# Attention rounds: the subtraction of the maxima on GpSimd, its bound on ScalarE, value spreading shared by both

## The chip, the cores and the metric

The kernel is one program on one core of a Trainium2 chip. The metric is its device time in microseconds (us); the time of before is the median of three runs. The engines are named as the profile names them: PE (TensorE), PEld (its weight loads), DVE (VectorE), ACT (ScalarE), POOL (GpSimd) and SP, which here only starts transfers.

## The reference, cut to what matters

The whole reference is two transformer-like layers over `x` of 4 x 1024 x 256 (a gated recurrence, a second recurrent layer, differential attention with an MLP, a mixture of experts). Only the differential attention is touched. Its input is handled as 8 sequences of 512 rows, and attention is taken *between heads* of one row, not between rows:

```
q = (x @ Wq.T) -> (n, 2H, D) * D ** -0.5        # 32 half-heads of D = 8
k = (x @ Wk.T) -> (n, 2H, D)
v = (x @ Wv.T) -> (n, H, 2 D)                   # 16 heads of 16
att = softmax(nan_to_num(q k^T), axis=-1)       # 32 x 32 for each row
att2 = att[first kind] - lam * att[second kind] # 16 x 16
out = rmsnorm(att2 @ v) * (1 - LAMBDA_INIT) @ Wo.T + bo
```

## The kernel before, in words

`program` runs the stages one behind the other, with a barrier between them: `gru`, `ffn`, then `attention` and `mlp` for each of two halves (`h` = 0, 1) of the rows, then `moe`. `attention(c, h, own)` has one block with a hand-written order for each engine and semaphores between them; no scheduler moves anything. It first projects and transposes (PSUM banks of `work`, taken out by ACT and DVE in `empty`), then runs 16 *rounds* (`GB`), each with 128 rows' softmaxes on 128 partitions, and then normalises the outputs and multiplies by `w_o`.

A round `i` handles this chain, for tiles of 128 x 1024 (4*G8 = 32 groups of NH = 32 scores for each partition):

- SP copies the keys into the block-diagonal `Kbd` by four DMAs (`spread_k`); ACT scales eight groups of the queries into `Qs` (`take_q`, L1160).
- PE: `scores` (L1282), 32 products on quarters of the array, into four banks `SC`, which have no second buffer.
- DVE: `clamp` (L1408) and `lower` (L1414) bring `SC` into `T` and free it; then the maxima of the groups, `top` (L1416) and `mx` (L1418); then `T = min(T, FMAX) - mx` (L1420).
- ACT: `exponent` (L1164) in place. DVE: `sums`, the sum (L1428) and its reciprocal (L1430).
- POOL: `normalize` (L1109) multiplies by the reciprocal into `PN`, and `spread_v` (L1117) spreads the values, 128 x 256, over the eight column blocks of the block-diagonal `Vbd`, 128 x 2048, by a mask.
- PE: `combine` (L1295), then `weigh` (L1315) against `Vbd`, then `turn_o` (L1304), a transpose. ACT takes each product out of PSUM: `take_att`, `take_pv`, `take_o` (all L1141).

`T`, `Vbd`, `PN`, `Z`, `Kbd`, `Qs` have two buffers each. POOL's loop is `normalize(i)`, then a wait for `t_ready(i + 1)`, which the subtraction on DVE gives, then `spread_v(i + 1)`:

```
for i in range(GB):
    normalize(i, i % 2)
    if 2 <= i + 1 < GB:
        pool.wait_ge(t_ready, upto(i + 1))
        spread_v(i + 1, (i + 1) % 2)
```

DVE's loop puts the sums of the round before between `clamp` and `lower`.

Of the kernel before, what the change touches and what calls it, by code (L numbers as in the profile page):

```python
# [11 lines left out]
ALU = mybir.AluOpType  # L12
# [933 lines left out]
def attention(c, h, own):  # L946
# [8 lines left out]
    AREA = TH * DM  # L955
# [25 lines left out]
    Qs = c.sb("Qs", [P, 2, G8, NH], ctx=own)  # L981
    Vbd = c.sb("Vbd", [P, 2, TH, P], ctx=own)
    T = c.sb("T", [P, 2, 4 * G8, NH], ctx=own)
    top = c.sb("top", [P, 4 * G8, 2], ctx=own)
    mx = c.sb("mx", [P, 4 * G8], ctx=own)
# [49 lines left out]
    with nc.Block() as block:  # L1035

        def empty(n, copy):

            bank = work[:, n % 6, :]
            if n < V0:  # L1040
                q, j = ((QT, n - HD0) if n < HD0 + 8 else (KT, n - HD0 - 8))
                return copy(q[:, :, 4 * j:4 * j + 4].rearrange("p g n -> p n g"),
                            bank.rearrange("p (n g) -> p n g", n=4))
# [35 lines left out]
        def _(pool):  # L1079
# [24 lines left out]
            def normalize(i, s):  # L1104
# [19 lines left out]
            for i in range(GB):  # L1124
                normalize(i, i % 2)
                if 2 <= i + 1 < GB:
                    pool.wait_ge(t_ready, upto(i + 1))
                    spread_v(i + 1, (i + 1) % 2)

        @block.scalar  # L1130
        def _(act):
# [10 lines left out]

            for b in range(B):
# [5 lines left out]
            for n in range(HD0, O0):  # L1149
                if by_act[n]:  # L1150
                    act.wait_ge(full, h * JOBS + n + 1)
                    empty(n, copy).then_inc(empty_a, 1)

            def take_q(i, s):
                if i >= 2:
                    act.wait_ge(s_ready, upto(i - 2))
                else:
                    act.wait_ge(empty_a, h * ACTS + emptied(HD0 + 6))
                    act.wait_ge(empty_d, h * DVES + emptied(HD0 + 7))
                act.activation(Qs[:, s], QT[:, i * G8:(i + 1) * G8, :], ACT.Copy, scale=float(D_ ** -0.5)).then_inc(q_ready, 1)  # L1160

            def exponent(i, s):
                act.wait_ge(t_ready, upto(i))
                act.activation(T[:, s], T[:, s], ACT.Exp).then_inc(e_ready, 1)  # L1164

# [56 lines left out]
        def _(pe):  # L1222
# [136 lines left out]
        def _(dve):  # L1359
# [35 lines left out]
            for n in range(8):  # L1395
                layernorm(n)
            for n in range(HD0, O0):
                if not by_act[n]:
                    dve.wait_ge(full, h * JOBS + n + 1)
                    empty(n, dve.tensor_copy).then_inc(empty_d, 1)  # L1400

            def clamp(i, s):

                dve.wait_ge(s_ready, upto(i))
                if i >= 2:
                    dve.wait_ge(norm_ready, upto(i - 2))
                flat = T[:, s].rearrange("p (r g) n -> p r (g n)", r=4)
                dve.tensor_scalar(flat, SC, 0.0, -FMAX, ALU.min, ALU.max).then_inc(clamped, 1)  # L1408

            def lower(i, s):  # L1410

                flat = T[:, s].rearrange("p (r g) n -> p r (g n)", r=4)
# [3 lines left out]
                dve.tensor_reduce(top[:, :, 0], T[:, s], AX.X, ALU.max).then_inc(top_ready, 1)  # L1416
# [904 lines left out]
```

## Time and profile before

| | before |
|---|---|
| time, median of 3 runs | 1422.9 us (1421.48 to 1424.42) |
| time of the profiled execution | 1424.01 us |
| its span | 1422.2 us |
| PE busy | 1089.9 us (77%) |
| DVE busy | 864.0 us (61%) |
| ACT busy | 568.1 us (40%) |
| POOL busy | 388.9 us (27%) |
| sum, POOL `spread_v` L1117 | 32 instructions, 117.4 us |
| sum, POOL `normalize` L1109 | 32 instructions, 61.2 us |

Busy times are sums over the whole span, in which the stages with other limits lie too. The first half's rounds begin in the profile at 489.3 us, the second half's at 843.8 us.

### The profile page before, as it was taken

What the parts mean: (1) busy time and instruction counts of PE and PEld (TensorE: products, weight loads), DVE (VectorE), ACT (ScalarE), POOL (GpSimd) and SP (SyncE); (2) the same over time, 40 slices, a digit from 0 to 9 for tenths busy, and PEclk for the clock granted to TensorE, in tenths of its full rate; (3) what the DMA queues carried; (4) which work ended last, traced back from release to release, by engine and by line L of the source; (5) the groups of instructions that cost most, each with busy time, mean ns of one, the idle gap of its engine ahead of it and who ended that gap; (6) DMA issues with size and microseconds to landing.
All of it is one profiled execution on the core that took longest, in us unless ns stands there. A gap on an engine that the chain in (4) does not pass through costs nothing. (4 is left out here: it accounts for less than half of the span.)

```text
span 1422.2 us, 23468 instructions
## 1 busy us (share of the span) xinstructions
PE 1089.9 (77%) x9343; PEld 892.4 (63%) x9344; DVE 864.0 (61%) x1458; ACT 568.1 (40%) x934; POOL 388.9 (27%) x291
## 2 busy tenths in 40 slices
PE   6979988979937766566994776666799575999970
PEld 5658878979913755455993375555699474666640
DVE  6677736476485599845547569984654763222217
ACT  6556504335224434334552443433555331333320
POOL 1000001040144268800102326880100211444422
PEclk9999997999969979988997898998899656999995
DMA  7040011000000000001000000000100840111117
GB/s 256 2 125 1 1 44 50 1 0 2 1 0 0 14 20 24 10 0 64 1 1 1 0 16 21 21 10 1 63 1 1 287 157 15 59 59 59 57 40 236
DMA packets 44344, 61.18 MB, mean 43 GB/s; under 512 B 5380, under 2 KB 36884, under 8 KB 43988
## 3 DMA queue, kind: packets, MB, share of 16 engines
q1 hardware_dynamic: 39160, 45.39, 9.7%
q0 software_dynamic: 3744, 10.23, 2.3%
q10 hardware_dynamic: 1344, 4.19, 0.8%
q8 instruction: 70, 1.15, 0.3%
q14 instruction: 26, 0.21, 0.0%
HBM read 42.07 MB, written 13.53 MB: 39 GB/s over the span
## 5 line engine op out<-in xcount | busy, mean ns | idle before, releaser
L1141 ACT COPY at_area<-at_work 128x512 f32<-128x512 f32 (+1 forms) x144 | 98.7, 733 | 95.5 <-PE at_work L1241 42.0
L1117 POOL TENSOR_TENSOR at_Vbd<-at_area,maskV 128x2048 f32<-128x2048 f32 x32 | 117.4, 3672 | 34.1 <-DVE at_T L1420 34.1
L52 DVE TENSOR_TENSOR ml_rT<-ml_r_in,ml_rT 128x512 fp32r<-128x512 f32 x64 | 44.2, 691 | 89.9 <-ACT ml_r_in L1553 89.7
L1282 PE MATMUL at_work<-at_Kbd,at_Qs 32*32 32x128 f32 x2048 | 50.5, 306 | 55.0 <-DVE at_T L1414 51.4
L2187 DVE TENSOR_TENSOR moe_a<-moe_up,moe_b 128x512 f32<-128x512 f32 x39 | 27.0, 692 | 102.8 <-PE moe_up L2123 102.8
L1282 PEld LDWEIGHTS at_work<-at_Kbd,at_Qs 32*32 32x32 f32 x2048 | 40.4, 114 | 63.8 <-issue 60.3
L1164 ACT ACTIVATE at_T<-at_T 128x1024 f32<-128x1024 f32 x32 | 33.8, 1057 | 112.2 <-DVE at_T L1420 112.2
L1552 ACT ACTIVATE ml_rT<-ml_f,cols 128x512 fp32r<-128x512 f32 x64 | 44.3, 692 | 85.3 <-PE ml_f L47 85.3
L2123 PE MATMUL moe_up<-moe_w,moe_hsT 128*128 x156 | 77.6, 621 | 0.4 <-issue 0.4
L2142 PEld LDWEIGHTS moe_dn<-moe_w,moe_aT 128*128 128x128 f32 x312 | 59.2, 190 | 25.2 <-issue 19.2
L2142 PE MATMUL moe_dn<-moe_w,moe_aT 128*128 x312 | 73.8, 379 | 0.8 <-ACT moe_aT L2165 0.8
L1241 PE MATMUL at_work<-w_qk,at_area 128*128 128x512 f32 x128 | 66.5, 679 | 9.6 <-ACT at_area L1137 9.6
L45 PE MATMUL ml_f<-ml_w,ml_rT 128*128 128x256 f32 x256 | 71.7, 280 | 0.0
L46 PE MATMUL ml_f<-ml_w,ml_rT 128*128 128x256 f32 x256 | 71.1, 278 | 0.0
L47 PE MATMUL ml_f<-ml_w,ml_rT 128*128 128x256 f32 x256 | 71.0, 277 | 0.0
L2095 POOL DMA_INDIRECT y_dram<-moe_ys,moe_token_out x39 | 38.5, 988 | 100.1 <-DVE moe_ys L2196 100.1
L1109 POOL TENSOR_TENSOR at_area<-at_T,at_Z 128x1024 f32<-128x1024 f32 x32 | 61.2, 1912 | 17.1 <-DVE at_Z L1430 17.1
L45 PE MATMUL ffn_gp<-ffn_hT,ffn_w 128*128 128x256 f32 x192 | 56.5, 294 | 10.4 <-DVE ffn_hT L52 10.4
L45 PE MATMUL ml_f<-ml_hT,ml_w 128*128 128x512 f32 x128 | 51.9, 405 | 9.2 <-DVE ml_hT L52 9.2
L2161 ACT ACTIVATE moe_a<-moe_a 128x512 f32<-128x512 f32 x39 | 24.5, 629 | 84.4 <-DVE moe_a L2187 84.4
L46 PE MATMUL ffn_gp<-ffn_hT,ffn_w 128*128 128x256 f32 x192 | 55.6, 290 | 0.0
L47 PE MATMUL ffn_gp<-ffn_hT,ffn_w 128*128 128x256 f32 x192 | 55.5, 289 | 0.0
(318 smaller groups left out, 3222.5 us busy)
## 6 DMA issues: line engine op xcount, KB each, us to landing
moe_w<-in_moe_w SPq DMA_DIRECT2D x16, 512.0 KB, 10.6
at_Kbd<-at_area SPq DMA_DIRECT2D x128, 32.0 KB, 1.8
ml_w_in<-in_w SPq DMA_DIRECT2D x4, 1024.0 KB, 6.7
h_dram<-moe_hrow SPq DMA_DIRECT2D x8, 512.0 KB, 7.7
moe_y<-y_dram SPq DMA_DIRECT2D x4, 1024.0 KB, 9.6
out<-X SPq DMA_DIRECT2D x8, 512.0 KB, 2.9
X<-in_x SPq DMA_DIRECT2D x6, 512.0 KB, 9.6
rows<-mod_rows_dram SPq DMA_DIRECT2D x1, 3072.0 KB, 10.5
```

Of the source, the lines that this page charges most:

```text
L45: pe.matmul(out, lhs[0], rhs[0], start=start, stop=False)
L46: pe.matmul(out, lhs[0], rhs[1], start=False, stop=False)
L47: return pe.matmul(out, lhs[1], rhs[0], start=False, stop=stop)
L52: return eng.tensor_tensor(low, x, high.bitcast(F32), ALU.subtract)
L1109: pool.tensor_tensor(PN[:, s].rearrange("p k n a -> p n k a"), T[:, s].rearrange("p n (k a) -> p n k a", k=2), Z[:, s].unsqueeze(2).unsque ...
L1117: pool.tensor_tensor(Vbd[:, s].rearrange("p t (G d) -> p t G d", d=DV), VT[:, i, :, :].unsqueeze(2).broadcast_to([P, TH, G8, DV]), c.maskV ...
L1141: return act.copy(out, in_)
L1241: last = pe.matmul(work[:, n % 6, :], tok[:, k, t, b, :], c.w_qk[:, k, :], start=(k == 0), stop=(k == KD - 1))
L1282: last = pe.matmul(SC[NH * j:NH * (j + 1), q, g2 * P:(g2 + 1) * P], Qs[rows, s, g, :], Kbd[rows, s, :, g, :], start=True, stop=True)
L1552: act.activation(rT[:, n % RING, 0, :], f1[:, n % 2, :], ACT.Relu, bias=c.cols[:, col:col + 1])
L2123: last = pe.matmul(up[:, j % 2, :], hsT[:, j % 2, k, :], w1[:, bass.ds(e, 1), k, :], start=(k == 0), stop=(k == KD - 1))
L2142: last = pe.matmul(dn[:, j % 2, 0:DM], aT[:, j % 2, m, :], w2[:, bass.ds(e, 1), m, :], start=(m == 0), stop=(m == HM // P - 1))
```

## The change

It touches nothing but the rounds and the two copies that feed them.

- The subtraction leaves DVE. POOL computes `mx - T` in place (`below_top`, L1108), ACT bounds it by a Relu (L1169) and takes `exp(-x)` (L1171). `mx` gets two buffers, `T` three.
- `Qs` and `take_q` go. The factor D^-0.5 is applied where the transposed queries leave PSUM (`scaled`, in place of a plain copy); PE reads `QT` itself.
- `spread_v` is divided: POOL spreads column blocks 4 to 7 (L1125), ACT blocks 0 to 3, by four ACTIVATEs with the mask's column as scale (L1178).
- POOL no longer waits for `t_ready`; its loop is `below_top(i)`, `normalize(i - 1)`, `spread_v(i)`. DVE's loop is `clamp(j)`, `lower(j)`, `sums(j - 1)`. On PE `combine`, `weigh` and `turn_o` come one round later.

```diff
+            def below_top(i):
+                pool.wait_ge(mx_ready, upto(i))
+                pool.tensor_tensor(T[:, i % 3], mx[:, i % 2].unsqueeze(2).broadcast_to([P, 4 * G8, NH]), T[:, i % 3],
+                                   ALU.subtract).then_inc(t_ready, 1)
...
             spread_v(0, 0)
             spread_v(1, 1)
-            for i in range(GB):
-                normalize(i, i % 2)
-                if 2 <= i + 1 < GB:
-                    pool.wait_ge(t_ready, upto(i + 1))
-                    spread_v(i + 1, (i + 1) % 2)
+            for i in range(GB + 1):
+                if i < GB:
+                    below_top(i)
+                if i:
+                    normalize(i - 1)
+                if 2 <= i < GB:
+                    spread_v(i, i % 2)
...
+            def exponent(i):
+                act.wait_ge(t_ready, upto(i))
+                act.activation(T[:, i % 3], T[:, i % 3], ACT.Relu).then_inc(bounded, 1)
+                act.wait_ge(bounded, upto(i))
+                act.activation(T[:, i % 3], T[:, i % 3], ACT.Exp, scale=-1.0).then_inc(e_ready, 1)
+
+            def spread_v(i, s):
+
+                if i >= 2:
+                    act.wait_ge(pv_ready, upto(i - 2))
+                for G in range(BY_ACT):
+                    last = act.activation(Vbd[:, s, :, G * DV:(G + 1) * DV], VT[:, i, :, :], ACT.Copy,
+                                          scale=c.maskV[:, G:G + 1])
+                last.then_inc(vbd_ready, 1)
...
             for j in range(GB + 3):
-                if 0 <= j - 1 < GB:
-                    exponent(j - 1, (j - 1) % 2)
                 if 0 <= j - 2 < GB:
                     take_att(j - 2, j % 2)
                 if 0 <= j - 3 < GB:
                     take_o(j - 3, (j - 3) % 2)
+                if j < GB:
+                    exponent(j)
                 if 0 <= j - 2 < GB:
                     take_pv(j - 2, j % 2)
-                if j + 2 < GB:
-                    take_q(j + 2, j % 2)
+                if 2 <= j < GB:
+                    spread_v(j, j % 2)
...
-            for j in range(GB + 2):
+            for j in range(GB + 3):
                 if j + 1 < GB:
                     scores(j + 1, (j + 1) % 2)
-                if 0 <= j - 1 < GB:
-                    combine(j - 1, (j - 1) % 2)
                 if 0 <= j - 2 < GB:
-                    turn_o(j - 2, j % 2)
-                if 0 <= j - 1 < GB:
-                    weigh(j - 1, (j - 1) % 2)
+                    combine(j - 2, j % 2)
+                if 0 <= j - 3 < GB:
+                    turn_o(j - 3, (j - 3) % 2)
+                if 0 <= j - 2 < GB:
+                    weigh(j - 2, j % 2)
...
-                dve.tensor_reduce(mx[:], top[:], AX.X, ALU.min).then_inc(mx_ready, 1)
-                dve.wait_ge(mx_ready, upto(i))
-                dve.scalar_tensor_tensor(T[:, s], T[:, s], FMAX, mx[:].unsqueeze(2).broadcast_to([P, 4 * G8, NH]),
-                                         ALU.min, ALU.subtract).then_inc(t_ready, 1)
+                if i >= 2:
+                    dve.wait_ge(t_ready, upto(i - 2))
+                dve.tensor_reduce(mx[:, i % 2], top[:], AX.X, ALU.min).then_inc(mx_ready, 1)
...
             for j in range(GB + 1):
                 if j < GB:
-                    clamp(j, j % 2)
+                    clamp(j)
+                    lower(j)
                 if j:
                     sums(j - 1, (j - 1) % 2)
-                if j < GB:
-                    lower(j, j % 2)
```

POOL in the first rounds of a half, before. The names are output and inputs; `at_area` is `VT` as an input and `PN` or the cleared `attT` as an output.

```order
L1102 MEMSET at_area 128x1024
L1117 TENSOR_TENSOR at_Vbd<-at_area,maskV 128x2048 x2
L1109 TENSOR_TENSOR at_area<-at_T,at_Z 128x32x2x16 x2
L1117 TENSOR_TENSOR at_Vbd<-at_area,maskV 128x2048
L1109 TENSOR_TENSOR at_area<-at_T,at_Z 128x32x2x16
```

The same place after:

```order
L1103 MEMSET at_area 128x1024
L1125 TENSOR_TENSOR at_Vbd<-at_area,maskV 128x16x64 x2
L1108 TENSOR_TENSOR at_T<-at_mx,at_T 128x1024 x2
L1116 TENSOR_TENSOR at_area<-at_T,at_Z 128x32x2x16
L1108 TENSOR_TENSOR at_T<-at_mx,at_T 128x1024
L1116 TENSOR_TENSOR at_area<-at_T,at_Z 128x32x2x16
L1125 TENSOR_TENSOR at_Vbd<-at_area,maskV 128x16x64
```

The spreading is half as wide, and the subtraction stands a round ahead of the multiplication on the same engine: three instructions of 1024 elements a round instead of one of 2048 and one of 1024.

ACT at the same place, from the last copies of the values to the first full round, before (`at_area` is `QT` as the input of `at_Qs`, else `attT`, `O` or `OT`):

```order
L1141 COPY at_area<-at_work 128x4x16x4 x8
L1160 ACTIVATE at_Qs<-at_area 128x256 x3
L1164 ACTIVATE at_T<-at_T 128x1024
L1160 ACTIVATE at_Qs<-at_area 128x256
L1164 ACTIVATE at_T<-at_T 128x1024
L1141 COPY at_area<-at_work 128x16x16
L1141 COPY at_area<-at_work 128x512
```

and after:

```order
L1151 COPY at_area<-at_work 128x4x16x4 x8
L1178 ACTIVATE at_Vbd<-at_area,maskV 128x16x16 x8
L1169 ACTIVATE at_T<-at_T 128x1024
L1171 ACTIVATE at_T<-at_T 128x1024
L1169 ACTIVATE at_T<-at_T 128x1024
L1171 ACTIVATE at_T<-at_T 128x1024
L1151 COPY at_area<-at_work 128x16x16
L1169 ACTIVATE at_T<-at_T 128x1024
L1171 ACTIVATE at_T<-at_T 128x1024
L1151 COPY at_area<-at_work 128x512
L1178 ACTIVATE at_Vbd<-at_area,maskV 128x16x16 x4
```

The scaling of the queries is gone from the rounds, each round has one more pass over `T` and four pieces of the spreading, and the copies out of PSUM follow one round later.

## Rows read from the trace of the kernel before

**Rows 1.** Timeline, POOL, DVE and ACT, one round of the first half

```profile
558.77 3.67 POOL L1117 TENSOR_TENSOR at_Vbd<-at_area,maskV 128x2048 f32<-128x2048 f32 x1 [1.16 <-DVE at_T L1420]
...
561.34 1.16 DVE L1414 SCALAR_TENSOR_TENSOR at_T<-at_work,at_T 128x1024 f32<-128x1024 f32 x1
...
562.39 1.91 POOL L1109 TENSOR_TENSOR at_area<-at_T,at_Z 128x1024 f32<-128x1024 f32 x1
562.53 1.22 DVE L1416 TENSOR_REDUCE at_top<-at_T 128x32 f32<-128x1024 f32 x1
...
563.78 0.22 DVE L1418 TENSOR_REDUCE at_mx<-at_top 128x32 f32<-128x64 f32 x1
564.04 1.35 DVE L1420 SCALAR_TENSOR_TENSOR at_T<-at_T,at_mx 128x1024 f32<-128x1024 f32 x1
...
565.31 1.21 DVE L1408 TENSOR_SCALAR at_T<-at_work 128x1024 f32<-128x1024 f32 x1
565.42 1.06 ACT L1164 ACTIVATE at_T<-at_T 128x1024 f32<-128x1024 f32 x1 [3.24 <-DVE at_T L1420]
565.47 3.68 POOL L1117 TENSOR_TENSOR at_Vbd<-at_area,maskV 128x2048 f32<-128x2048 f32 x1 [1.16 <-DVE at_T L1420]
...
566.51 1.22 DVE L1428 TENSOR_REDUCE at_Z<-at_T 128x32 f32<-128x1024 f32 x1
...
567.77 0.35 DVE L1430 RECIPROCAL at_Z<-at_Z 128x32 f32<-128x32 f32 x1
...
568.04 1.16 DVE L1414 SCALAR_TENSOR_TENSOR at_T<-at_work,at_T 128x1024 f32<-128x1024 f32 x1
```

**Rows 2.** Timeline, PE and ACT's small passes in the same round

```profile
562.64 1.36 PE L1282 MATMUL at_work<-at_Kbd,at_Qs 32*32 32x128 f32 x64 [1.42 <-DVE at_T L1414]
...
564.36 1.20 PE L1295 MATMUL at_tp<-combine,at_area 128*64 128x64 f32 x32 [0.36 <-POOL at_area L1109]
...
565.49 0.66 PE L1304 MATMUL at_work<-ident,at_area 128*128 128x128 f32 x4
...
566.39 0.35 ACT L1141 COPY at_area<-at_tp 128x256 f32<-128x256 f32 x1
...
566.64 0.65 ACT L1141 COPY at_area<-at_work 128x256 f32<-128x256 f32 x1
...
566.84 1.08 PE L1315 MATMUL at_tp<-at_Vbd,at_area 128*32 128x128 f32 x32 [0.69 <-issue]
...
567.98 0.59 ACT L1141 COPY at_area<-at_tp 128x512 f32<-128x512 f32 x1 [0.69 <-PE at_tp L1315]
...
568.46 0.42 ACT L1160 ACTIVATE at_Qs<-at_area 128x256 f32<-128x256 f32 x1
```

**Rows 3.** Timeline, start of the first half's rounds

```profile
490.25 7.28 POOL L1117 TENSOR_TENSOR at_Vbd<-at_area,maskV 128x2048 f32<-128x2048 f32 x2
...
493.41 2.23 PE L1282 MATMUL at_work<-at_Kbd,at_Qs 32*32 32x128 f32 x64 [2.74 <-DVE at_T L1414]
...
494.81 3.80 DVE L1420 SCALAR_TENSOR_TENSOR at_T<-at_T,at_mx 128x1024 f32<-128x1024 f32 x1
```

**Rows 4.** Windows, first half: busy time, then PEclk, DMA share, GB/s

```profile
490.00:500.00 10.00, 2.90 (x96) 2.12 (x86) 9.08 (x7) 1.77 (x3) 7.53 (x3) 0.58 0.09 28
...
520.00:560.00 40.00, 27.95 (x793) 22.91 (x792) 39.18 (x43) 17.02 (x31) 33.03 (x13) 0.91 0.08 23
```

**Rows 5.** Timeline, end of the first half's rounds, last multiplication and last copy

```profile
602.62 1.91 POOL L1109 TENSOR_TENSOR at_area<-at_T,at_Z 128x1024 f32<-128x1024 f32 x1
...
610.07 0.59 ACT L1141 COPY at_area<-at_tp 128x256 f32<-128x256 f32 x1 [0.74 <-PE at_tp L1304]
```

**Rows 6.** Single lines, POOL elsewhere: duration in ns, min/median/max

```profile
L1097 POOL TENSOR_TENSOR l_H<-l_H,bo x8: 2348/2366/2392, 442.9 to 804.3; 128x1024 f32<-128x1024 f32 x8
L671 POOL TENSOR_TENSOR ffn_Y<-ffn_Y,rows x16: 1283/1468/2307, 298.3 to 397.5; 128x512 f32<-128x512 f32 x16
```

**Rows 7.** Timeline, ACT at the start of the second half's rounds

```profile
845.67 1.28 ACT L1164 ACT_TABLE_LOAD   x1
```

More of the change, by code:

```diff
@@ L954, in attention @@
     c.phase = f"at{h}_"
-    AREA = TH * DM
+    AREA, BY_ACT = TH * DM, 4
     area0 = c.sb("area0", [P, AREA], ctx=own)
@@ L980, in attention @@
     Kbd = c.sb("Kbd", [P, 2, 4, G8, NH], ctx=own)
-    Qs = c.sb("Qs", [P, 2, G8, NH], ctx=own)
     Vbd = c.sb("Vbd", [P, 2, TH, P], ctx=own)
-    T = c.sb("T", [P, 2, 4 * G8, NH], ctx=own)
+    T = c.sb("T", [P, 3, 4 * G8, NH], ctx=own)
     top = c.sb("top", [P, 4 * G8, 2], ctx=own)
-    mx = c.sb("mx", [P, 4 * G8], ctx=own)
+    mx = c.sb("mx", [P, 2, 4 * G8], ctx=own)
     Z = c.sb("Z", [P, 2, 4 * G8], ctx=own)
@@ L1035, in attention, with empty @@
     with nc.Block() as block:
-        def empty(n, copy):
+        def empty(n, copy, scaled=None):
             bank = work[:, n % 6, :]
@@ L1041, in empty @@
                 q, j = ((QT, n - HD0) if n < HD0 + 8 else (KT, n - HD0 - 8))
-                return copy(q[:, :, 4 * j:4 * j + 4].rearrange("p g n -> p n g"),
-                            bank.rearrange("p (n g) -> p n g", n=4))
+                return (scaled if q is QT else copy)(q[:, :, 4 * j:4 * j + 4].rearrange("p g n -> p n g"),
+                                                     bank.rearrange("p (n g) -> p n g", n=4))
             if n < VT0:
@@ L1141, in copy, with scaled @@
                 return act.copy(out, in_)
+            def scaled(out, in_):
+                return act.activation(out, in_, ACT.Copy, scale=float(D_ ** -0.5))
             for b in range(B):
@@ L1151, in _ @@
                     act.wait_ge(full, h * JOBS + n + 1)
-                    empty(n, copy).then_inc(empty_a, 1)
-            def take_q(i, s):
-                if i >= 2:
[L1156 to L1164, printed above, removed]
+                    empty(n, copy, scaled).then_inc(empty_a, 1)
+            def exponent(i):
[4 more added lines that the diff above has]
+            def spread_v(i, s):
+                if i >= 2:
+                    act.wait_ge(pv_ready, upto(i - 2))
[3 more added lines that the diff above has]
+                last.then_inc(vbd_ready, 1)
             def take_att(i, s):
@@ L1181, in take_o @@
                      PV[s].rearrange("p (r j a) -> p r j a", r=4, j=4)[:, :, :, 0:H_]).then_inc(o_ready, 1)
+            emptied_wait(act, O0 - 2, h)
+            emptied_wait(act, O0 - 1, h)
             for i in range(2):
-                take_q(i, i)
+                spread_v(i, i)
             act.wait_ge(padded, h + 1)
             for j in range(GB + 3):
-                if 0 <= j - 1 < GB:
-                    exponent(j - 1, (j - 1) % 2)
                 if 0 <= j - 2 < GB:
@@ L1281, in scores @@
                         j, g2 = g // 2, g % 2
-                        last = pe.matmul(SC[NH * j:NH * (j + 1), q, g2 * P:(g2 + 1) * P], Qs[rows, s, g, :],
+                        last = pe.matmul(SC[NH * j:NH * (j + 1), q, g2 * P:(g2 + 1) * P], QT[rows, i * G8 + g, :],
                                          Kbd[rows, s, :, g, :], start=True, stop=True)
@@ L1396, in _, with scaled @@
                 layernorm(n)
+            def scaled(out, in_):
+                return dve.tensor_scalar(out, in_, float(D_ ** -0.5), None, ALU.mult)
             for n in range(HD0, O0):
@@ L1399, in _, with clamp, lower @@
                     dve.wait_ge(full, h * JOBS + n + 1)
-                    empty(n, dve.tensor_copy).then_inc(empty_d, 1)
-            def clamp(i, s):
+                    empty(n, dve.tensor_copy, scaled).then_inc(empty_d, 1)
+            def clamp(i):
                 dve.wait_ge(s_ready, upto(i))
-                if i >= 2:
-                    dve.wait_ge(norm_ready, upto(i - 2))
-                flat = T[:, s].rearrange("p (r g) n -> p r (g n)", r=4)
+                if i >= 3:
+                    dve.wait_ge(norm_ready, upto(i - 3))
+                flat = T[:, i % 3].rearrange("p (r g) n -> p r (g n)", r=4)
                 dve.tensor_scalar(flat, SC, 0.0, -FMAX, ALU.min, ALU.max).then_inc(clamped, 1)
-            def lower(i, s):
-                flat = T[:, s].rearrange("p (r g) n -> p r (g n)", r=4)
+            def lower(i):
+                t = T[:, i % 3]
+                flat = t.rearrange("p (r g) n -> p r (g n)", r=4)
                 dve.wait_ge(clamped, upto(i))
```

25 lines of the change are left out of this document (14 added, 11 removed).

## Prediction

> **What bounds the kernel now.** I read the timeline of the rounds first, since the change touches nothing else. In the middle of a half DVE is never idle: from one `lower` at 561.34 to the next at 568.04 it starts `top`, `mx`, the subtraction, `clamp`, the sum and the reciprocal back to back, 6.70 us a round [rows 1]. The reader is to see a second loop of the same length in the same rows. POOL's spreading starts at 565.47, 0.08 us after the subtraction has ended (564.04 + 1.35 = 565.39). It takes 3.62 us until `normalize` can start (558.77 to 562.39), and that takes 1.91 us, to 564.30. The subtraction had started at 564.04, but ended 1.09 us after `normalize` did. 0.08 + 3.62 + 1.91 + 1.09 = 6.70 us. So the subtraction seems to wait for a running POOL instruction. The start of the half shows it at full size: a subtraction that starts at 494.81, while POOL's two spreadings run from 490.25 to 497.53, lasts 3.80 us and ends at 498.61, again 1.08 us behind POOL [rows 3]. The other DVE instructions keep their 1.16 to 1.22 us with POOL busy beside them [rows 1].
>
> PE has 1.36 + 1.20 + 0.66 + 1.08 = 4.30 us a round [rows 2], ACT 1.06 [rows 1] + 0.35 + 0.65 + 0.59 + 0.42 = 3.07 us [rows 2]. Both wait.
>
> The Trainium skill, "SBUF — State Buffer", section "SBUF: two separate sides", has the rule: a DVE instruction with two SBUF inputs and a GpSimd one that reads SBUF exclude each other for the whole instruction. The trace agrees, with 3.80 us at the start against 1.35 in the middle.
>
> **The change, engine by engine.** *DVE* loses the subtraction, 1.27 us from its start to that of `clamp` (564.04 to 565.31) [rows 1]. 6.70 - 1.27 = 5.43 us stay. `clamp` and `lower` now depend on each other, but so do `lower` and `top` now, with a gap of 0.03 us; I leave it out. What is left on DVE reads PSUM and at most one SBUF tile, like the instructions that POOL did not disturb, so I price the lock at zero. Were the sum or `top` to be caught by it, a round would grow by up to 1.9 us; the rows exclude that.
>
> *POOL* has `below_top`, `normalize`, and half the spreading. From 1.91 us for 1024 elements and 3.67 for 2048 [rows 1] half the spreading costs 1.91. Starts follow 0.05 us ahead of the recorded end (3.67 against 3.62), so each counts 1.86. `below_top` isn't in the trace. Lower bound 1.91: `normalize` too reads one full tile and one operand that is repeated inside (over 16 elements; here over 32). Upper bound 2.37, as for the addition of `bo1`, whose second operand isn't repeated inside [rows 6]. That the kind of arithmetic makes the difference speaks against L671: it is a multiplication without inner repetition, 1.28 us for 512 elements at least [rows 6], which is the slow rate. I take 1.91. Sum 3 x 1.86 = 5.58 us a round.
>
> The Trainium skill, "GPSIMD Engine Reference", section 3.1, gives about 2.6 cycles an element for two inputs, and 4497 ns for 2048: 2.25 us for 1024, and 6.75 for three, by which the rounds would get no shorter. The rows hold that rate for L1097 and L671, not for the two instructions that stay in the rounds.
>
> *ACT* loses `take_q` (0.42) and gets a Relu, priced as the exponent on the same tile, 1.06 plus 0.05 for the wait, and four pieces of 128 x 256. One of them lies between the scaling of `Qs`, 0.42, and `take_o`, 0.65 with scattered writes [rows 2]; I take 0.5. Sum 3.07 - 0.42 + 1.11 + 2.0 = 5.8, less about 0.1 for each of nine starts that overlap (566.39 to 566.64 for a copy of 0.35 [rows 2]) = 4.9 us. At 0.65 apiece 5.5: still under POOL.
>
> *PE* keeps 4.30 us. `scores` without `Qs` waits for nothing later than before. The scaling moved into the copies of the queries replaces a copy by one scaled copy on the same engine and tile, in a stretch that this change leaves alone; I price it at zero. If each of the 16 (8 a half) were dearer by 0.1 us and none hidden, it would be 1.6 us in all.
>
> So a round goes from 6.70 to 5.58 us, with POOL as the new bound, if the dependencies allow. They do: the round's chain `clamp` 1.2, `lower` 1.2, `top` and `mx` 1.5, `below_top` 1.9, Relu and exponent 2.2, sum and reciprocal 1.6, `normalize` 1.9, each after a wait, is 11.5 us, and `T` has three buffers (3 x 5.58 = 16.7). `normalize(i - 1)` follows `below_top(i)`, by which time its reciprocal has been ready for over 1 us.
>
> *Start.* The first maxima are ready at 494.8, as now (the subtraction started at 494.81 [rows 3]); POOL's two half spreadings end at 490.25 + 3.8 = 494.1. `below_top(0)` ends at 496.8, Relu and exponent at 499.0. PE's second scores end at 493.41 + 2.23 = 495.6 [rows 3], DVE has their maxima at 499.7, those of round 2 at 505.1, of round 3 at 510.5. POOL, from `below_top(2)` at 505.1, has `normalize(1)` and the first half spreading behind it, to 510.7. From there it is never idle: `below_top(3)` at 510.7, `below_top(15)` at 510.7 + 12 x 5.58 = 577.7.
>
> *End.* From there: `below_top` 1.9, two passes of ACT 2.2, sum and reciprocal 1.6, the waits 0.15, so `normalize(15)` starts 5.85 us later, behind POOL's other two (3.7 + 1.9 = 5.6), at 583.5. From its start to the last copy's end it was 610.66 - 602.62 = 8.0 us [rows 5]: 591.6. Gain 610.7 - 591.6 = 19.1 us a half.
>
> *The clock.* PE was granted 0.58 of full speed at the start and 0.91 from 520 to 560 [rows 4]. Scores took 2.23 us there at 1.2 GHz against 1.36 at 2.4 GHz [rows 2, 3], 1.64 times as long, and all four groups would take 1.64 x 4.30 = 7.05. Such a round is above 6.70 only slightly, which is why it cost nearly nothing; it is 1.5 us above 5.58. 0.91 means 18% of 40 us at half the clock, 7 us or one round; with another at the start, where PE has part of its work, some 1.6 us a half. 19.1 - 1.6 = 17.5, and 35.0 for both.
>
> *Table load.* In the second half ACT's 1.28 us load lay in idle time at 845.67 [rows 7]. Now it stands between the first Relu and the exponent, on the start's chain: 1.3 us lost at most. 35.0 - 1.3 = 33.7. Against the profiled execution's 1424.0 that is 1390.3; it is 1.1 above the median, so 1389 to 1390. I say **1390**.
>
> **Rivals.**
> - *`below_top` at the slow rate.* 0.46 us a round more, 5.5 over twelve rounds, 11 for both halves; but then PE's slow rounds are covered again as to 1 us: 1390 + 11 - 1 = 1400. For it: no row has the repeated operand first, or a subtraction. Against it: L671 above. The rate of the Trainium skill's "GPSIMD Engine Reference", section 3.1, points here.
> - *ACT becomes the bound*, with pieces of 0.8 us or late copies that hold up `weigh` and so the next spreading: 3.3 + 4 x 0.7 + 0.2 = 6.3 us a round, 0.7 x 12 x 2 = 17 lost: 1407. Against it: no pass of 256 elements here took over 0.65.
> - *It doesn't do what it says*: the rounds stay near 6.70 since another engine locks or waits. Only the start's gain stays, about 6 us a half (2.6 us of lock in the first round [rows 3], and sums that no longer stand between the first `clamp` and the maxima behind it): between 1410 and 1424.
> - *Slower: PE's clock stays at 1.2 GHz through the rounds*, as in its first 10 us of the profile [rows 4]. The round is then PE's 7.05 us plus handovers that 4.30 us of work hid; two of 0.3 make 7.65. The end, worked out as above, equals the old one at (610.7 - 8.0 - 5.85 - 510.7) / 12 = 7.18 us a round, so it decides from there: 0.47 x 12 x 2 = 11 slower, 1435. Against it: the clock rose to 0.91 [rows 4] while PE was busy for 4.3 of 6.7 us; it will be 4.3 of 5.6.
>
> **How the numbers follow.** Forecast 0.66 (own range 1384 to 1395), slow `below_top` 0.17 (1396 to 1404), ACT or late copies 0.08, rounds near the old length 0.06 (half of it within the bounds), slower 0.03. A measurement of this kernel tells 0.2% (2.8 us) from no change. Range 1383 to 1404, which leaves out what is beyond the second case. Faster 0.93, same 0.04, slower 0.03.
>
> **What the profile after would show.** POOL back to back in the rounds, starts of `below_top` 5.58 us apart, and `below_top` at 1.91 us (2.3 proves the first rival). DVE idle for about 0.15 us a round. No DVE row of the rounds stretched. ACT's pieces 0.4 to 0.65 us. Rounds 3 to 15 in 67 us, from `scores(0)` to the last copy 102 to 104 us instead of 121.3. It would be wrong if POOL showed idle time behind `rz_ready` or `mx_ready`, if ACT had none, or if the mean granted clock of the rounds fell well under 0.85.

## The result, and the profile after

The changed kernel takes 1387.96 us (median of 4 runs, 1384.21 to 1389.64), the kernel before 1423.22 us beside it: a ratio of 0.975, 95% interval 0.9726 to 0.9773. The profiled execution took 1389.64 us, with a span of 1387.9 us.

The timeline of one round in the middle of the first half, POOL, DVE and ACT (start, duration, engine, line; in brackets the idle time before and what ended it). It answers to [rows 1] and, for ACT, to [rows 2]:

```profile
546.51 1.91 POOL L1108 TENSOR_TENSOR at_T<-at_mx,at_T 128x1024 f32<-128x1024 f32 x1
546.56 1.16 DVE L1429 TENSOR_SCALAR at_T<-at_work 128x1024 f32<-128x1024 f32 x1
...
547.75 1.23 DVE L1436 SCALAR_TENSOR_TENSOR at_T<-at_work,at_T 128x1024 f32<-128x1024 f32 x1
548.38 1.92 POOL L1116 TENSOR_TENSOR at_area<-at_T,at_Z 128x1024 f32<-128x1024 f32 x1
548.45 1.06 ACT L1169 ACTIVATE at_T<-at_T 128x1024 f32<-128x1024 f32 x1 [0.59 <-POOL at_T L1108]
549.01 1.22 DVE L1438 TENSOR_REDUCE at_top<-at_T 128x32 f32<-128x1024 f32 x1
...
549.54 1.06 ACT L1171 ACTIVATE at_T<-at_T 128x1024 f32<-128x1024 f32 x1
550.25 1.90 POOL L1125 TENSOR_TENSOR at_Vbd<-at_area,maskV 128x1024 f32<-128x1024 f32 x1
...
550.63 1.22 DVE L1449 TENSOR_REDUCE at_Z<-at_T 128x32 f32<-128x1024 f32 x1
550.97 1.71 ACT L1178 ACTIVATE at_Vbd<-at_area,maskV 128x256 f32<-128x256 f32 x4
...
551.88 0.35 DVE L1451 RECIPROCAL at_Z<-at_Z 128x32 f32<-128x32 f32 x1
552.10 1.92 POOL L1108 TENSOR_TENSOR at_T<-at_mx,at_T 128x1024 f32<-128x1024 f32 x1
```

POOL's three instructions follow each other with no gap: `below_top` at 546.51, `normalize` at 548.38, half the spreading at 550.25, `below_top` at 552.10. A round is 5.59 us, where it was 6.70. ACT waits 0.59 us for POOL in each. No DVE instruction waits for POOL inside itself; `lower` takes 1.23 us in place of 1.16 in all 32 rounds, but that is not POOL's doing, since it ran beside POOL before, too [rows 1]; `clamp` takes 1.16 in place of 1.21.

The rounds of the first half run from 489.94 to 592.76 and those of the second from 827.85 to 930.56, which is 102.8 and 102.7 us against 121.3 and 121.6 before (the last copy's end for the first half is in a fence below). So the rounds give 18.5 + 18.9 = 37.4 us. The span fell by 34.4 us; the other 3.0 were lost ahead of the first rounds (0.6), between the two halves' rounds (2.0) and behind the second (0.4). In a second profiled execution of the same kernel (span 1382.8 us) the rounds took 102.8 and 103.1 us, and the three stretches around them were 2.3 us shorter, 1.1 shorter and 0.9 longer than before. They differ from run to run and have no cause in this change that I could find. The copies that now scale the queries are not it: on DVE they take 1051 ns for 1052 before, and ACT's 20 passes of 128 x 512 out of PSUM ahead of the first rounds take 19.5 us together, as before.

### The profile page after: what moved, and what is told of

It reads as the page before. It is cut to its first block and busy times, and to the rows that moved or that the text cites. A ratio compares the mean times of both kernels' runs of the same rounds, so it can differ in the third digit from the quotient of the medians.

```text
span 1387.9 us, 23618 instructions
## 1 busy us (share of the span) xinstructions
PE 1087.5 (78%) x9343; PEld 892.1 (64%) x9344; DVE 819.0 (59%) x1426; ACT 637.5 (46%) x1062; POOL 391.1 (28%) x323
## 5 line engine op out<-in xcount | busy, mean ns | idle before, releaser
L1151 ACT COPY at_area<-at_work 128x512 f32<-128x512 f32 (+1 forms) x136 | 91.0, 707 | 96.6 <-PE at_work L1259 41.5
L1299 PE MATMUL at_work<-at_Kbd,at_area 32*32 32x128 f32 x2048 | 49.6, 303 | 29.6 <-DVE at_T L1436 27.3
L45 PE MATMUL ffn_gp<-ffn_hT,ffn_w 128*128 128x256 f32 x192 | 57.6, 300 | 10.5 <-DVE ffn_hT L52 10.5
L1299 PEld LDWEIGHTS at_work<-at_Kbd,at_area 32*32 32x32 f32 x2048 | 39.8, 113 | 38.8 <-issue 35.3
L1108 POOL TENSOR_TENSOR at_T<-at_mx,at_T 128x1024 f32<-128x1024 f32 x32 | 61.3, 1915 | 11.2 <-DVE at_mx L1442 11.2
L1125 POOL TENSOR_TENSOR at_Vbd<-at_area,maskV 128x1024 f32<-128x1024 f32 x32 | 60.6, 1896 | 2.3 <-PE at_work L1333 2.3
L695 ACT ACTIVATE ffn_G<-ffn_gp,cols 128x256 f32<-128x256 f32 x72 | 30.2, 471 | 65.0 <-PE ffn_gp L47 65.0
L46 PE MATMUL ffn_gp<-ffn_hT,ffn_w 128*128 128x256 f32 x192 | 56.6, 295 | 0.0
```

The source lines that it names most:

```text
L45: pe.matmul(out, lhs[0], rhs[0], start=start, stop=False)
L46: pe.matmul(out, lhs[0], rhs[1], start=False, stop=False)
L1108: pool.tensor_tensor(T[:, i % 3], mx[:, i % 2].unsqueeze(2).broadcast_to([P, 4 * G8, NH]), T[:, i % 3], ALU.subtract).then_inc(t_ready, 1)
L1151: return act.copy(out, in_)
```

## The experiments

All ratios are to the kernel before, run beside. This took 1423.2 us beside the changed kernel, 1425.4 beside `by2`, `t_two`, `full_operand` and the first `by5`, 1427.4 beside `sub_on_dve`, `before_nowait`, `before_split` and `preload`, and 1426.6 beside the rest; so times of different groups are compared by their ratios. "Round" is the spacing of the first maxima's instruction (`top`) in the middle of a half, "half" the time from the first scores to the last `take_o`.

| kernel | time, us | ratio (95%) | round, us | halves, us |
|---|---|---|---|---|
| before | 1423.22 | 1 | 6.70 | 121.3, 121.6 |
| changed | 1387.96 | 0.975 (0.9726 to 0.9773) | 5.59 | 102.8, 102.7 |
| `full_operand` | 1397.74 | 0.9807 (0.9788 to 0.9827) | 6.05 | 108.9, 108.9 |
| `by2` | 1413.67 | 0.9919 (0.9895 to 0.9943) | 6.52 | 115.9, 117.4 |
| `by5` | 1383.92 | 0.9724 (0.9697 to 0.975) | 5.36 | 101.5, 99.3 |
| `t_two` | 1453.73 | 1.02 (1.0178 to 1.0222) | 7.96 | 134.6, 136.3 |
| `sub_on_dve` | 1415.35 | 0.9913 (0.9894 to 0.9933) | 6.62 | 117.1, 117.2 |
| `before_nowait` | 1499.05 | 1.0506 (1.0488 to 1.0525) | 9.43 | 158.7, 158.9 |
| `before_split` | 1416.59 | 0.9945 (0.9922 to 0.9969) | 6.58 | 117.0, 117.0 |
| `preload` | 1391.8 | 0.9745 (0.9728 to 0.9761) | 5.59 | 102.8, 102.8 |
| `no_relu` | 1389.63 | 0.974 (0.971 to 0.9771) | 5.59 | 102.3, 103.4 |
| `after_again` | 1389.08 | 0.9743 (0.972 to 0.9765) | 5.59 | 102.8, 103.1 |
| `by5_again` | 1385.7 | 0.971 (0.9685 to 0.9735) | 5.36 | 101.4, 99.5 |
| `by5_preload` | 1385.89 | 0.971 (0.9682 to 0.9738) | 5.36 | 101.5, 99.7 |

### Does a repeated operand make POOL's instruction cheap?

`full_operand` subtracts from a tile of 1024 loaded elements in place of the repeated maxima, so what follows is not the softmax of the scores:

```diff
-                pool.tensor_tensor(T[:, i % 3], mx[:, i % 2].unsqueeze(2).broadcast_to([P, 4 * G8, NH]), T[:, i % 3],
+                pool.tensor_tensor(T[:, i % 3], c.rows1[:, 0, 0:4, :].rearrange("p r (g n) -> p (r g) n", n=NH), T[:, i % 3],
                                    ALU.subtract).then_inc(t_ready, 1)
```

> The changed kernel, in which below_top subtracts from a full tile of 1024 elements (rows1) instead of from the 32 maxima repeated 32 times; so what comes after is not the softmax of the scores. Theory (POOL reads a repeated operand for less): below_top takes 2.3 to 2.4 us in place of 1.91, the round 6.04 us, the kernel 12 to 13 us more, 1400. Rival (1.9 us is the price of 1024 elements in this stage whatever is read, and the slower additions elsewhere have another cause): 1.91 us, 1388.

The lines of the tile `T`, first of the changed kernel, min/median/max in ns:

```profile
L1108 POOL TENSOR_TENSOR at_T<-at_mx,at_T x32: 1907/1913/1932, 495.5 to 917.9; 128x1024 f32<-128x1024 f32 x32
```

and of `full_operand`:

```profile
L1108 POOL TENSOR_TENSOR at_T<-rows,at_T x32: 2341/2374/2392, 492.9 to 924.1; 128x1024 f32<-128x1024 f32 x32
```

The same subtraction, the same tile written, only one operand read in full: 2.37 in place of 1.91 us. That is the price of the addition of `bo1` in [rows 6]. The round grew by the same 0.46 us, from 5.59 to 6.05. So the price of this subtraction follows the repetition, and it passes into the round whole.

### Is POOL's sum the round?

`by2` and `by5` change one number:

```diff
-    AREA, BY_ACT = TH * DM, 4
+    AREA, BY_ACT = TH * DM, 5
```

> The changed kernel with only two of eight column blocks spread by ACT, six by POOL. Theory (POOL is the round): POOL's spreading takes about 2.78 us in place of 1.89, the round 6.45 us, the kernel about 26 us more, 1414. Rival (the round is a chain of dependencies, to which the spreading doesn't belong): rounds stay near 5.6 us, 1388.

> The changed kernel with the spreading divided 5 to 3: ACT takes five column blocks, POOL three. Theory (POOL's three instructions are the round): POOL falls from 5.59 to about 5.15 us a round, and DVE is the next bound at its own 5.36 us (500.22 to 505.58 in the profile after), so the rounds take 5.36 us, and the kernel 0.23 x 24 = 5 to 6 us less, 1382 to 1383. Rival (ACT or PE is about to bind as well: ACT has 4.9 us a round and gets 0.4 more): rounds stay at 5.6 or grow, 1388 or more.

Both rounds went by the theory: 6.52 us with six blocks on POOL (6.45 expected), and 5.36 with three blocks on it. In `by5` POOL is no longer the bound, as a round of its timeline (POOL and DVE) shows:

```profile
551.14 0.22 DVE L1442 TENSOR_REDUCE at_mx<-at_top 128x32 f32<-128x64 f32 x1
551.27 1.21 DVE L1449 TENSOR_REDUCE at_Z<-at_T 128x32 f32<-128x1024 f32 x1
...
551.44 1.91 POOL L1108 TENSOR_TENSOR at_T<-at_mx,at_T 128x1024 f32<-128x1024 f32 x1
552.52 0.35 DVE L1451 RECIPROCAL at_Z<-at_Z 128x32 f32<-128x32 f32 x1
...
553.31 1.91 POOL L1116 TENSOR_TENSOR at_area<-at_T,at_Z 128x1024 f32<-128x1024 f32 x1
...
555.18 1.46 POOL L1125 TENSOR_TENSOR at_Vbd<-at_area,maskV 128x768 f32<-128x768 f32 x1
...
556.50 0.22 DVE L1442 TENSOR_REDUCE at_mx<-at_top 128x32 f32<-128x64 f32 x1
556.63 1.21 DVE L1449 TENSOR_REDUCE at_Z<-at_T 128x32 f32<-128x1024 f32 x1
...
556.79 1.91 POOL L1108 TENSOR_TENSOR at_T<-at_mx,at_T 128x1024 f32<-128x1024 f32 x1
```

POOL's spreading ends at 555.18 + 1.46 = 556.64, and its next `below_top` starts at 556.79, 0.07 us behind the maxima that DVE finishes at 556.50 + 0.22 = 556.72. DVE goes round in 556.63 - 551.27 = 5.36 us with no gap.

`by5` against the changed kernel was measured again with both on one chip:

> The changed kernel itself, once more, so that the division 5 to 3 can be compared with it on one chip: 0.975 of the kernel before.

> The division 5 to 3 once more, beside the changed kernel. Theory (rounds of 5.36 us in place of 5.59): 5 to 6 us less than the changed kernel, ratio to before 0.971. Rival (what the shorter round gives is lost where PE is granted less of its clock): equal to the changed kernel within 2 us.

The halves are 2 x 2.5 us shorter on average (101.4 + 99.5 = 200.9 against 102.8 + 103.1 = 205.9), the medians 3.4 us, and the ratios' intervals overlap (0.9685 to 0.9735 and 0.972 to 0.9765). In the records `by5` has the shorter rounds and halves; its total is clearly better than before, but against the changed kernel it isn't told apart by the times alone. At the halves' ends it gives some back: the last `normalize` waits 1.07 and 0.60 us for the sums (0.17 in the changed kernel), and from its start to the last copy it takes 8.5 and 7.2 us (6.9). Why the first half keeps so much less than the second wasn't tried.

### What does the subtraction's place alone give?

`sub_on_dve` puts it back, and leaves out the Relu:

```diff
                 dve.tensor_reduce(mx[:, i % 2], top[:], AX.X, ALU.min).then_inc(mx_ready, 1)
+                dve.wait_ge(mx_ready, upto(i))
+                dve.scalar_tensor_tensor(t, t, FMAX, mx[:, i % 2].unsqueeze(2).broadcast_to([P, 4 * G8, NH]),
+                                         ALU.min, ALU.subtract).then_inc(t_ready, 1)
...
-                if i < GB:
-                    below_top(i)
...
-                act.activation(T[:, i % 3], T[:, i % 3], ACT.Relu).then_inc(bounded, 1)
-                act.wait_ge(bounded, upto(i))
-                act.activation(T[:, i % 3], T[:, i % 3], ACT.Exp, scale=-1.0).then_inc(e_ready, 1)
+                act.activation(T[:, i % 3], T[:, i % 3], ACT.Exp).then_inc(e_ready, 1)
```

> The changed kernel with the subtraction back on DVE (and no Relu on ACT): POOL has only normalize and half the spreading; all else as changed. Theory (DVE's sum of instructions, and a subtraction that waits for a POOL instruction in progress): the round is DVE's 5.36 plus 1.3 to 1.4 us, 6.65 to 7.0 depending on what POOL has just started; 1412 to 1424. So nearly all of the gain goes. Rival (the gain came from the other parts, the third buffer, the divided spreading and the later products): rounds of 5.6 to 6.0 us, 1388 to 1397.

```profile
562.53 1.89 POOL L1125 TENSOR_TENSOR at_Vbd<-at_area,maskV 128x1024 f32<-128x1024 f32 x1
...
564.46 1.22 DVE L1440 SCALAR_TENSOR_TENSOR at_T<-at_T,at_mx 128x1024 f32<-128x1024 f32 x1
```

The round is 6.62 us and the halves 117.07 and 117.19. Of the 37.4 us of the rounds the subtraction's move (with its Relu) thus gives 117.07 + 117.19 - 102.83 - 102.71 = 28.7, and all the other parts of the change together 8.7. None of this is waiting for POOL: POOL's spreading ends at 562.53 + 1.89 = 564.42, 0.04 us before the subtraction starts, and all 32 subtractions of this kernel take 1.22 us. What moves away is DVE's own work: its round is 6.62 us with the subtraction and 5.36 without it (`by5`).

### The lock: three kernels on the same point

`before_split` is the kernel before with the spreading divided as in the change, and nothing else (the subtraction and `Qs` stay where they were):

```diff
-                pool.tensor_tensor(Vbd[:, s].rearrange("p t (G d) -> p t G d", d=DV),
+                pool.tensor_tensor(Vbd[:, s].rearrange("p t (G d) -> p t G d", d=DV)[:, :, BY_ACT:, :],
...
+                for G in range(BY_ACT):
+                    last = act.activation(Vbd[:, s, :, G * DV:(G + 1) * DV], VT[:, i, :, :], ACT.Copy,
+                                          scale=c.maskV[:, G:G + 1])
+                last.then_inc(vbd_ready, 1)
...
                 if j + 2 < GB:
                     take_q(j + 2, j % 2)
+                if 2 <= j < GB:
+                    spread_v(j, j % 2)
```

> The kernel before with one part of the change alone: the spreading divided between POOL and ACT, four blocks each. Theory (a circle of spreading, normalize and locked subtraction makes 6.70 us, and DVE's sum without the lock is 6.57): POOL's spreading ends early, the subtraction is free of it and takes 1.22 us, rounds of 6.57 us, and the first one loses its 2.6 us of waiting: 0.13 x 24 + 2 x 2 = 5 to 7 us, 1416 to 1418. Rival (POOL doesn't matter as long as DVE is busy all the time): 1423, no change.

The subtraction and POOL in its timeline:

```profile
559.15 1.91 POOL L1110 TENSOR_TENSOR at_area<-at_T,at_Z 128x1024 f32<-128x1024 f32 x1 [0.83 <-DVE at_Z L1447]
...
561.69 1.22 DVE L1437 SCALAR_TENSOR_TENSOR at_T<-at_T,at_mx 128x1024 f32<-128x1024 f32 x1
...
562.99 1.89 POOL L1118 TENSOR_TENSOR at_Vbd<-at_area,maskV 128x1024 f32<-128x1024 f32 x1 [1.93 <-DVE at_T L1437]
```

POOL has gaps now, `normalize` ends at 561.06, 0.6 us before the subtraction starts, and this takes 1.22 us. The rounds are 6.58 us from the first to the last, also the first, and the halves fell from 121.5 to 117.0: 9 us for both, about the same as all the parts beside the subtraction's move gave above. DVE had been busy the whole time before, too; part of it was waiting. So of the old 6.70 us the lock was 0.12, and in each half's first round 2.6; the other 6.58 were DVE's own work.

`before_nowait` takes one line out of the kernel before:

```diff
                 if 2 <= i + 1 < GB:
-                    pool.wait_ge(t_ready, upto(i + 1))
                     spread_v(i + 1, (i + 1) % 2)
```

> The kernel before, with nothing changed but POOL's wait for t_ready taken out of its loop, so that spread_v(i + 1) starts right behind normalize(i). Theory (the subtraction waits for a POOL instruction in progress, for as long as that takes): the subtraction, which is ready 0.3 us before normalize ends, finds the spreading in progress or next, and lasts 1.35 us if DVE gets in between the two, up to 5 us if it does not; rounds of 6.6 us in the one case, 8 to 10 us in the other (1455 or more). Rival (no exclusion; the 0.13 us is some other delay): subtractions of 1.22 us and rounds of 6.57 us, 1420.

```profile
566.07 3.66 POOL L1117 TENSOR_TENSOR at_Vbd<-at_area,maskV 128x2048 f32<-128x2048 f32 x1
566.49 0.22 DVE L1417 TENSOR_REDUCE at_mx<-at_top 128x32 f32<-128x64 f32 x1
566.74 4.07 DVE L1419 SCALAR_TENSOR_TENSOR at_T<-at_T,at_mx 128x1024 f32<-128x1024 f32 x1
570.74 1.21 DVE L1407 TENSOR_SCALAR at_T<-at_work 128x1024 f32<-128x1024 f32 x1
...
573.62 1.91 POOL L1109 TENSOR_TENSOR at_area<-at_T,at_Z 128x1024 f32<-128x1024 f32 x1 [3.89 <-DVE at_Z L1429]
```

The spreading has begun 0.67 us before the subtraction and ends at 569.73. The subtraction ends at 570.81, 1.08 us behind it, the distance of [rows 1] and [rows 3], and 28 of the 32 rounds, from the third of each half on, pay it: 4.07 in place of 1.22 us, 9.43 in place of 6.58. Fewer waits, and 5% slower. What the expectation asked, which engine gets in first when both stand ready, isn't answered: here POOL had always started already.

### Two buffers of T

`t_two` gives `T` two buffers (each `T[:, i % 3]` becomes `T[:, i % 2]`), and `clamp(i)` waits for `normalize(i - 2)`:

```diff
-    T = c.sb("T", [P, 3, 4 * G8, NH], ctx=own)
+    T = c.sb("T", [P, 2, 4 * G8, NH], ctx=own)
...
-                if i >= 3:
-                    dve.wait_ge(norm_ready, upto(i - 3))
+                if i >= 2:
+                    dve.wait_ge(norm_ready, upto(i - 2))
```

> The changed kernel with two buffers of T in place of three, so that clamp(i) waits for normalize(i - 2). Theory: since normalize(i - 1) now stands behind below_top(i) on POOL, the two wait in a circle: clamp(i + 1) to the maxima 4.0 us, below_top 1.9, normalize 1.9, 7.8 us a round, dearer than before the change; the kernel takes about 62 us more, 1450. Rival (the reckoning of the prediction, the round's chain of 11.5 us over two buffers): 5.8 us a round, 1393.

```profile
561.94 1.91 POOL L1108 TENSOR_TENSOR at_T<-at_mx,at_T 128x1024 f32<-128x1024 f32 x1 [2.33 <-DVE at_mx L1442]
...
563.81 1.91 POOL L1116 TENSOR_TENSOR at_area<-at_T,at_Z 128x1024 f32<-128x1024 f32 x1
565.83 1.23 DVE L1429 TENSOR_SCALAR at_T<-at_work 128x1024 f32<-128x1024 f32 x1 [2.45 <-POOL at_area L1116]
```

`clamp` waits 2.45 us for `normalize`, and `below_top` 2.33 us for the maxima: the circle that was expected, 7.96 us. The third buffer is not an extra of this change, but what makes it work; the quotient of chain by buffers, with which the prediction argued, would have given 5.8 us here.

### What ACT's new work costs

`no_relu` leaves the bound out, so that differences go into the exponential as they are:

> The changed kernel without the Relu on ACT, so that the differences go to the exponential unbounded (for these inputs they are not negative). Theory (POOL is the round, ACT has 0.6 us of slack in each): rounds stay at 5.59 us, and only the end of each half is shorter by the Relu's 1.1 us: 2 us less, 1386 to 1388. Rival (ACT's order, with the Relu between below_top and the sums, is what the round waits for): rounds nearer to DVE's 5.36 us, 1382 or less.

```diff
-                act.activation(T[:, i % 3], T[:, i % 3], ACT.Relu).then_inc(bounded, 1)
-                act.wait_ge(bounded, upto(i))
```

Rounds of 5.59 us, as the theory says: the Relu is free in the rounds. The 2 us at the ends did not come, and should not have been expected: at a half's end `normalize(15)` stands behind POOL's other two instructions. In `no_relu` it starts 585.88 - 580.29 = 5.59 us behind `below_top(15)`, in the changed kernel 585.88 - 580.08 = 5.80 us. Beside it on the same chip the changed kernel took 1389.1 us, `no_relu` 1389.6.

`preload` loads the exponential's table early, and `by5_preload` does it with the division 5 to 3:

```diff
+    warm = c.sb("warm", [P, 1], ctx=own)
...
+            if h:
+                act.activation(warm[:], c.maskV[:, 0:1], ACT.Exp)
             emptied_wait(act, O0 - 2, h)
```

> The changed kernel with one ACTIVATE of 128 x 1 with the exponential ahead of ACT's first spreading in the second half, so that the table load of 1.28 us lies there and not between the first Relu and the first exponent. Theory (the load stands on the chain of the half's start): up to 1.3 us less, 1387. Rival (POOL and PE have slack for it before POOL becomes the bound): no change, 1388.

> The division 5 to 3 with the exponential's table loaded ahead of ACT's first spreading in the second half. With the division alone POOL has idle time in the rounds, so a start that is earlier should be passed on to the end: 0 to 1.3 us less than the division alone. If not, the load is hidden even then.

The changed kernel at the start of its second half, then `preload` there (DVE's sum of round 0 and ACT's load):

```profile
836.47 1.28 ACT L1171 ACT_TABLE_LOAD   x1
...
838.85 1.22 DVE L1449 TENSOR_REDUCE at_Z<-at_T 128x32 f32<-128x1024 f32 x1 [0.63 <-ACT at_T L1171]
```

```profile
831.09 1.28 ACT L1201 ACT_TABLE_LOAD   x1
...
841.90 1.21 DVE L1452 TENSOR_REDUCE at_Z<-at_T 128x32 f32<-128x1024 f32 x1
```

The load did cost DVE 0.63 us, and without it the maxima of round 2 follow those of round 1 after 5.36 in place of 6.09 us. But the second half takes 102.8 us without it, and 102.7 and 103.1 with it. The next section says where the 0.7 us went. With the division 5 to 3 it is no different: 99.7 us against 99.3 and 99.5, and 1385.9 us in all against 1385.7 beside it.

## Why the prediction was right

**The round, 5.58 us.** Measured 5.59, with the bound where it was put. Its three prices were 1.91 us each, and are 1.913, 1.914 and 1.893. The choice between 1.91 and 2.37 was the one that counted. It rested on one multiplication without repetition at the slow rate [rows 6], and `full_operand` confirms the reason as well as the value. The Trainium skill ("GPSIMD Engine Reference", section 3.1) gives about 2.6 cycles an element for two inputs, and 4497 ns for 2048 elements; half of that, 2.25 us, is an estimate for 1024. The traces come near it only where both operands are read in full (2.37 us); with one repeated they stay under it (1.91 us).

**The lock at zero.** Right: `clamp`, `lower`, `top` and the sums keep 1.16 to 1.23 us with POOL busy without a pause from 515 us on. DVE's own round came out at 5.36, not 5.43. That the old 6.70 us was a circle through the lock, not merely DVE's sum, is shown by `before_split` (6.58) and `before_nowait` (9.43). But the two were close: without the lock the round was 6.58, and `sub_on_dve`, without the lock, still has 6.62. The prediction took DVE's work out of the sum and so had the right gain. The rule of the Trainium skill, "SBUF — State Buffer", section "SBUF: two separate sides", that whichever of the two starts first keeps the other out for its whole instruction, fits all three kernels, as far as they show it: each of the 58 subtractions that start beside a running POOL instruction in the kernel before and in `before_nowait` ends 1.08 to 1.09 us behind it. The other order, POOL behind a subtraction that has started, occurs in none of the traces.

**ACT at 0.5 us a piece.** Four in 1.71 us, 0.497 each; ACT waits 0.59 us a round.

**The start.** Predicted: POOL without a pause from `below_top(3)` on, 21.4 us behind the first scores. Measured 23.0, and 22.9 in the second half. The rows of the changed kernel that carry this, PE's scores, `combine` and first `weigh`, POOL, and DVE's fourth and fifth `top`:

```profile
504.30 2.23 PE L1299 MATMUL at_work<-at_Kbd,at_area 32*32 32x128 f32 x64 [3.12 <-DVE at_T L1436]
...
506.47 2.03 PE L1312 MATMUL at_work<-combine,at_area 128*64 128x64 f32 x32
...
507.61 1.91 POOL L1116 TENSOR_TENSOR at_area<-at_T,at_Z 128x1024 f32<-128x1024 f32 x1
...
509.05 1.94 PE L1333 MATMUL at_work<-at_Vbd,at_area 128*32 128x128 f32 x32 [0.55 <-ACT at_area L1151]
...
509.55 1.22 DVE L1438 TENSOR_REDUCE at_top<-at_T 128x32 f32<-128x1024 f32 x1
...
511.08 1.89 POOL L1125 TENSOR_TENSOR at_Vbd<-at_area,maskV 128x1024 f32<-128x1024 f32 x1 [1.56 <-PE at_work L1333]
...
512.93 1.91 POOL L1108 TENSOR_TENSOR at_T<-at_mx,at_T 128x1024 f32<-128x1024 f32 x1
...
515.63 1.22 DVE L1438 TENSOR_REDUCE at_top<-at_T 128x32 f32<-128x1024 f32 x1
```

POOL waits 1.56 us for the first `weigh`, since the spreading of round 2 takes the buffer that this reads. And `weigh` is late because PE is at half its clock. The windows say so (busy time and count of PE, PEld, DVE, ACT, POOL, then the granted clock, DMA share and GB/s):

```profile
495.00:505.00 10.00, 4.21 (x136) 3.18 (x126) 8.85 (x11) 4.23 (x4) 5.69 (x3) 0.50 0.09 28
505.00:515.00 10.00, 9.45 (x227) 7.81 (x210) 9.23 (x12) 5.14 (x10) 7.70 (x5) 0.61 0.07 22
515.00:555.00 40.00, 30.14 (x976) 24.88 (x973) 38.10 (x44) 35.89 (x65) 40.00 (x22) 1.00 0.09 28
555.00:580.00 25.00, 18.78 (x563) 15.49 (x543) 23.30 (x27) 22.40 (x41) 25.00 (x14) 1.00 0.05 14
580.00:594.00 14.00, 8.81 (x185) 7.08 (x184) 2.20 (x5) 9.99 (x20) 7.62 (x5) 1.00 0.01 3
```

In the second of them PE is busy for 9.45 of 10 us at 0.61, and the round from 509.55 to 515.63 takes 6.08 us. That the clock is what made `weigh` late is an estimate: PE starts the scores ahead of it at 504.30, and these, `combine` and `weigh` take 2.23, 2.03 and 1.94 us; with 1.36, 1.20 and 1.08, as at full clock, and the gap of 0.55 us as it is, `weigh` would be done at about 508.5, before `normalize(1)` ends at 509.5, and POOL would not wait. The prediction had the clock as a term of its own, 1.6 us a half, half for the start and half for a later dip. The size was right, the place was not: all of it fell in the start, where 1.6 us were lost (`below_top(3)` at 512.93, against 510.7 + 0.63 for the first scores, which stand 0.63 us later in this execution). In the first half no dip came later; in the second the clock fell for 3.4 us from 915.6 on, and the rounds there stayed at 5.60 us. Over the rounds of either half the mean is 0.90.

This is also where `preload`'s 0.7 us went. Its rounds of the second half start with 4.90, 5.36, 5.36 and then have 6.17 and 5.78 us; those of the changed kernel have 4.90, 6.09, 5.36, 5.42. The earlier start ran into the stretch at half clock, which lasted longer there: 20.5 us, as in the changed kernel's first half, where the changed kernel's second has 17.1. The second execution of the changed kernel and the two of `by5` have 17.1 us in their second halves too, and `by5_preload` 20.5. So POOL runs without a pause 23.0 us behind the first scores in `preload`'s second half, and 22.9 in the changed kernel's, with the load. That the clock and not something else took the 0.7 us is argued from these executions and was not tried by itself, and why the stretch is shorter where the load comes late stays open.

**The table load, 1.3 us.** Priced at its full length. It held up DVE by 0.63 us, and nothing of it reached the end of the half. The term should have been 0, and at most 0.7.

**The end.** From `below_top(15)` to the last copy 13.9 us were predicted, and it took 592.76 - 580.08 = 12.7:

```profile
580.08 1.91 POOL L1108 TENSOR_TENSOR at_T<-at_mx,at_T 128x1024 f32<-128x1024 f32 x1
...
585.88 1.91 POOL L1116 TENSOR_TENSOR at_area<-at_T,at_Z 128x1024 f32<-128x1024 f32 x1 [0.17 <-DVE at_Z L1451]
...
587.85 1.20 PE L1312 MATMUL at_tp<-combine,at_area 128*64 128x64 f32 x32
...
592.18 0.58 ACT L1151 COPY at_area<-at_tp 128x256 f32<-128x256 f32 x1 [0.75 <-PE at_tp L1321]
```

`normalize(15)` came 5.80 us behind, for 5.85 predicted. But from there to the end it took 592.76 - 585.88 = 6.9 us, where [rows 5] had 8.0. In the kernel before the last `combine` took 2.03 us:

```profile
604.59 2.03 PE L1295 MATMUL at_tp<-combine,at_area 128*64 128x64 f32 x32 [2.63 <-POOL at_area L1109]
```

The mean granted clock from the last `normalize` on was 0.79 there; now it is 1.00, and the last `combine` takes 1.20 us. That this is an effect of the change isn't shown, and in part it is luck: of four such halves of the changed kernel three had 1.00, but the second of `after_again` 0.87 and 7.3 us, and the two halves of `full_operand` had 0.79 and 8.0 us, and 1.00 and 6.9 us. The prediction took a stretch whose length hangs on the clock over as a fixed 8.0 us.

**The sum.** Predicted for the rounds: 35.0, less 1.3. Measured: 37.4. The 3.7 us too little are the end (2 x 1.2) and the table load (1.3). The 3.0 us that other stages took back were not predicted, and by luck hid this error in the total: 33.7 us forecast, 34.4 between the two profiled executions, 35.3 between the medians.

**The rivals.** `below_top` at 2.37 us was worked out to give 1400; `full_operand` makes it happen and takes 1397.7. ACT's pieces never reached 0.65 us. The slow rival, PE at 1.2 GHz through the rounds, did not come: the clock was full from 515 us to the end of the first half's rounds, and in the second from 847 us but for those 3.4 us. In `before_nowait` it did fall: the mean granted clock of the whole program was 0.842 for 0.886, and the `weigh` products into one of the two banks took 417 ns in the median, for 273 in the kernel before and in `by5`. The round was still set by the stretched subtraction.

## What to carry to other kernels

An engine that the page shows as busy all the time may be waiting inside an instruction: compare one line's minimum, median and maximum, and look what ran on the other engine when it was long. When work is moved to an engine, price it by a row with the same kind of operands, not only the same size; then divide it until that engine's sum falls under the next one's, here three column blocks in place of four (5.36 in place of 5.59 us a round, though the whole kernel's time did not tell the two apart). And when a wait seems needless, ask what it keeps apart: the one on `t_ready` kept POOL off DVE's subtraction, and without it the kernel was 5% slower.

## What the runs showed of the hardware

- On POOL a two-input instruction of 128 x 1024 takes 1.91 us if one operand is repeated in its innermost dimension (a multiplication over 16 elements, a subtraction over 32), and 2.37 us if both are read in full (a subtraction in `full_operand`, an addition in [rows 6]).
- DVE's subtraction with two SBUF inputs, where it meets a running POOL instruction, is recorded from its own start to 1.08 us behind POOL's end, and counts as busy: 3.80 and 4.07 us for work of 1.22. The same operation with one input in PSUM (`lower`, 1.16 to 1.23 us), and reductions of SBUF tiles (1.16 to 1.22), were not touched in any of these kernels.
- The stretch from a half's last `normalize` to its last copy takes 6.9 us at a mean granted clock of 1.00 and 8.0 at 0.79, in the two halves of one execution of `full_operand`, with the same instructions.
